# A fused attention and ternary feed-forward block: the scaled copy of v, by GpSimd or by ScalarE

**Profile.** How to read it: one execution, slowest core, us unless ns; L and a number is a source line. 1 busy time by engine, 2 the same in 40 slices (tenths; PEclk the granted TensorE clock), 3 DMA queues, 4 the chain that set the end, 5 groups by cost and what they waited for, 6 DMA issues and landing times.

```text
span 345.8 us, 6053 instructions
## 1 busy us (share of the span) xinstructions
PE 287.4 (83%) x1983; PEld 161.9 (47%) x1996; DVE 271.4 (78%) x518; ACT 240.9 (70%) x348; POOL 210.3 (61%) x383
## 2 busy tenths in 40 slices
PE   0037697289997989999899989998999989999994
PEld 0024354155544654565456534654466535644341
DVE  4689769299999899988998899879866773488441
ACT  1827679459996787886778677786774687668820
POOL 8070236237526882889378946786478935876880
PEclk9999999789998999999999999999999999999999
DMA  4999999992296349742994099508912403041646
GB/s 163 299 184 337 206 271 216 209 246 97 64 220 84 63 92 238 128 94 44 218 196 93 10 183 193 135 31 168 168 34 60 91 2 63 0 123 42 101 80 174
DMA packets 112623, 46.84 MB, mean 135 GB/s; under 512 B 103761, under 2 KB 103761, under 8 KB 112081
## 3 DMA queue, kind: packets, MB, share of 16 engines
q1 hardware_dynamic: 112592, 46.46, 62.8%
HBM read 17.05 MB, written 4.19 MB: 61 GB/s over the span
## 4 chain that ended last, share of the span: by engine, by line
DVE 35%; PE 29%; issue 9%; POOL 9%; SPq 8%; DMA 7%; ACT 3%; POOLq 0%; DVEq 0%; ACTq 0%
PE ps_q L1090 8%; DVE neg_max L1537 7%; PE ps_f L1178 6%; SPq L338 6%; DMA v_in<-in_ctx 4%; DVE amax_h L1627 4%; PE ps_s L1075 3%; PE ps_f L1159 3%; DVE bn_y L1578 2%; DVE k_src L1527 2%; PE ps_f L1104 2%; DVE q_src L1483 2%; DVE bn_q L1461 2%; ACT pT L816 2%; POOL pT L574 2%
## 5 line engine op out<-in xcount | busy, mean ns | idle before, releaser
L816 ACT ACTIVATE pT<-ps_s,exp_scale 128x768 f32<-128x768 f32 x64 | 57.6, 900 | 34.1 <-PE ps_s L1076 33.5
L574 POOL TENSOR_SCALAR_AFFINE_SELECT pT<-pT 128x256 f32<-128x256 f32 x128 | 51.8, 431 | 45.2 <-ACT pT L816 43.1
L1537 DVE TENSOR_REDUCE neg_max<-ps_s 128x6 f32<-128x768 f32 x64 | 60.6, 951 | 16.4 <-PE ps_s L1052 16.3
L1159 PE MATMUL ps_f<-w_sign,yT 128*128 128x512 f16 x256 | 65.8, 379 | 4.9 <-ACT yT L776 3.5
L1090 PE MATMUL ps_q<-pT,v_aug 128*64 128x256 f32 (+1 forms) x512 | 56.4, 347 | 2.5 <-POOL pT L574 2.3
L798 ACT ACTIVATE h<-ps_f,dq_y 128x512 f32<-128x512 f32 x64 | 43.4, 686 | 19.1 <-PE ps_f L1161 16.2
L1047 PE MATMUL ps_s<-k_stack,q_stack 96*128 96x128 f16 x128 | 30.3, 236 | 23.9 <-DMA k_stack<-k_src 12.6
L1178 PE MATMUL ps_f<-w_sign,hT 128*128 128x512 f16 x192 | 44.7, 379 | 0.0
L1090 PEld LDWEIGHTS ps_q<-pT,v_aug 128*64 128x64 f32 x512 | 32.2, 140 | 24.0 <-issue 10.5
L1627 DVE TENSOR_REDUCE amax_h<-h 128x1 f32<-128x1024 f32 x32 | 38.0, 1211 | 2.7 <-ACT h L798 2.6
L1052 PE MATMUL ps_s<-mask,ident_b 128*128 128x256 bf16 x128 | 38.5, 301 | 0.0
(11 more groups left out here) (128 smaller groups left out, 568.1 us busy)
## 6 DMA issues: line engine op xcount, KB each, us to landing
x_in<-in_x SPq DMA_DIRECT2D x8, 512.0 KB, 4.4
v_in<-in_ctx SPq DMA_DIRECT2D x8, 512.0 KB, 5.0
out_y<-y_out SPq DMA_DIRECT2D x16, 256.0 KB, 2.3
h<-in_w1T SPq DMA_DIRECT2D x2, 1024.0 KB, 7.7
h<-in_w2T SPq DMA_DIRECT2D x2, 1024.0 KB, 9.6
h_int<-in_w1T SPq DMA_DIRECT2D x1, 1024.0 KB, 8.0
hT<-in_w1T SPq DMA_DIRECT2D x1, 1024.0 KB, 6.1
h_int<-in_w2T SPq DMA_DIRECT2D x1, 1024.0 KB, 9.5
```

The costliest lines, as they stand in the source:

```text
L574: last = pool.affine_select(out=diag, in_=diag, pattern=[[0, 2], [1, P]], compare_op=ALU.is_ge, fill=0.0, base=0, channel_multiplier=-1)
L816: act.activation(pT[p % 4][:], ps_s[0][:, :, 0:CAUSAL], ACT.Exp, scale=exp_scale[n % 2][:]).then_inc(exp_done, 1)
L1159: pe.matmul(ps_f[k % 2][:, :], yT[:, c, t, :], w1_sign[:, c, cols], start=c == 0, stop=False)
L1537: dve.tensor_reduce(neg_max[:, :, 2 * p:2 * p + 2].rearrange("p s h -> p h s"), bank[:, :, 0:CAUSAL].rearrange("p h (s k) -> p h s k", k=P ...
```

**Timings so far.**

| | before |
|---|---|
| median of 3 runs | 346.2 us |
| profiled execution, own time | 347.89 us |
| its span | 345.8 us |
| TensorE busy | 287.4 us (83%) |
| VectorE busy | 271.4 us (78%) |
| ScalarE busy | 240.9 us (70%) |
| GpSimd busy | 210.3 us (61%) |
| mean granted TensorE clock | 0.984 |

**Task.**

```python
x = x + tanh(g_xattn) * mha(layernorm(x), ctx, ctx)          # 16 heads of 32, causal softmax
x = x + tanh(g_ffn) * ffn(layernorm(x), w1, b1, w2, b2)      # 512 -> 2048 -> 512
def bit_linear(x, w, b):
    x = simple_rms_norm(x)
    x_q = round_to_127_levels_per_row(x)
    return x_q @ (sign(w) * mean(abs(w))).T + b
ffn = lambda x: bit_linear(gelu(bit_linear(x, w1, b1)), w2, b2)
```

**Patch.** The eight scaled copies of v move from GpSimd's program to ScalarE's. The GpSimd instruction multiplies by the gate and adds zero; the ScalarE instruction is an activation Copy with the gate as its scale. The places are: after tanh for n = 0, behind the last `keep_oT` of sequence 0 for n = 1, and between the second and the third piece of gelu for n = 2 to 7. `sum_weights` on ScalarE gets a wait on the load of its weights.

```diff
-            def copy_v(n):                       # gpsimd
-                pool.wait_ge(v_loaded[n % 2], 16 * (n // 2 + 1))
-                if n == 0:
-                    pool.wait_ge(consts_made, 6)
-                    pool.wait_ge(tanh_done, 1)
-                else:
-                    pool.wait_ge(pv_ready, PAIRS * n)
-                pool.tensor_scalar(v_aug[:, :, :, 0:HD], v_in[n % 2][:], tanhs[:, 0:1], 0.0,
-                                   ALU.mult, ALU.add).then_inc(v_ready, 1)
...
+            def copy_v(n):                       # scalar
+                act.wait_ge(v_loaded[n % 2], 16 * (n // 2 + 1))
+                if n == 0:
+                    act.wait_ge(consts_made, 6)
+                    act.wait_ge(tanh_done, 1)
+                else:
+                    act.wait_ge(pv_ready, PAIRS * n)
+                act.activation(v_aug[:, :, :, 0:HD], v_in[n % 2][:], ACT.Copy,
+                               scale=tanhs[:, 0:1]).then_inc(v_ready, 1)
...
             def sum_weights(piece):
                 at = piece % WB
+                act.wait_ge(w_loaded[at], 16 * (piece // WB + 1))
...
             tanh()
+            copy_v(0)
             take_weights(0)
...
             keep_oT(0, 7)
+            copy_v(1)
             sign_weights(4)
...
             gelu(0, 0)
             gelu(0, 1)
+            copy_v(2)
             k_high(3)
             turn_y(0, 1)
...
                 gelu(f, 0)
                 gelu(f, 1)
+                copy_v(n)                        # n = 3 to 6, f = n - 2
                 turn_y(f, 1)
...
             gelu(5, 1)
+            copy_v(7)
             turn_y(5, 1)
```

More of the change, by code:

```diff
@@ L592, in _ @@
             clear()
-            copy_v(0)
             mask_probs(0, 0)
@@ L604, in _ @@
             mask_probs(0, 7)
-            copy_v(1)
             mask_probs(1, 0)
@@ L621, in _ @@
             add_b2(0)
-            copy_v(2)
             add_residual(1, 2)
@@ L650, in _ @@
                 f = n - 2
-                copy_v(n)
                 rms_gain(f, 0)
@@ L678, in _ @@
             add_b2(5)
-            copy_v(7)
             gain_of_y(6)
```

**Predicted.** In the repeated rounds the chain of waits was taken to run through VectorE, the copy on GpSimd bounding nothing. The sum 1.2 + 0.1 - 0.5 = +0.8 us gave 347.0 us, range 345.7 to 348.2 us.

**Effect.** Run time went up by 1.0%.

| | before | after |
|---|---|---|
| median | 346.05 us (4 runs) | 349.12 us (4 runs, 348.62 to 351.4) |
| ratio after / before | | 1.010, 95% interval 1.006 to 1.0141 |
| profiled execution, own time | 347.89 us | 348.62 us |
| its span | 345.8 us | 346.6 us |
| VectorE busy | 271.4 us | 273.1 us (79%) |

The change makes the kernel 3.07 us slower. Only 0.8 us of that shows between the two profiled executions, because the execution profiled of the kernel before was a long one for its kernel (347.89 us against a median of 346.05) and the one profiled after was the shortest of its four.

What follows compares the result with a forecast made beforehand.

Steps and rivals of the forecast that it cites:

- Round n = 2: Loads for sequence 4: v moves 3.3 us, x behind it lands late for VectorE's statistics; 1.2 us of new waiting.
- The start: Copies for n = 0 and 1, ahead of the later rounds: the prediction's sum has no term for them.
- VectorE's relief: Four repeated rounds: VectorE's two key subtractions run faster without the copy on GpSimd, 0.13 us a round, 0.5 us over four.
- ScalarE's cost in those rounds: Four repeated rounds: the copy, about 1.05 us, delays the third gelu about 1 us; the delay is gone by the sixth.
- The end: Last round, n = 7: ScalarE has less slack there, so the copy costs 0.1 us.

**Why the prediction was wrong.**

The main cause of the outcome is the one that was named, mis-sized. The kernel became 3.07 us slower (349.12 against 346.05 us), and the larger part is one late load in one round. The load of v for sequence 4 waits for the copy of n = 2. On ScalarE that copy stands behind two gelus, so the load starts late, and the load of x behind it on the same queue lands 1.68 us after VectorE is ready for it. With that copy alone on ScalarE the kernel was 0.6% (0.26 to 0.94%), 2.3 us by the medians, slower; with all eight on ScalarE and the two loads swapped it was 346.47 us against 346.65 us.

The prediction forecast +0.8 us as 1.2 for round n = 2, plus 0.1 for the end, minus 0.5 for VectorE. Point by point:

- Round n = 2, "1.2 us of new waiting, and nothing behind it has slack". The mechanism was right and the term too small, by about 1 us. The queue issued v and x 0.02 and 0.43 us behind the copy, as close as expected. The x took 4.80 us to land, 0.3 us more than the 4.5 us taken, and VectorE was ready 4.62 us behind the end of the second gelu and not 4.87 us. That makes the wait 1.68 us. In the traces of the kernels before and after, the stretch around the wait grew by 1.70 us, so the wait went through in full. With this copy alone moved, the kernel lost 2.3 us by the medians: in its trace the wait was 1.93 us, TensorE's granted clock was 0.61, 0.50 and 0.50 from 106 to 112 us where the kernel before had 0.50, 0.65 and 1.00, and the stretch grew by 2.43 us. The prediction had no term for the clock; how much of the loss it is over many launches is not shown.
- The start, which the prediction left out of the sum. This miss is as large: forecast at nothing, it cost about 1 us. With only the first two copies moved the kernel took 346.80 us against 345.75 us, 0.42% (0.14 to 0.70%) more. Where this 1 us goes is not settled. The traces cannot show it: ahead of 96 us they differ by up to 4.8 us among the eight, with no order by where these two copies are made.
- VectorE's relief, "0.13 us a round, 0.5 us over four". It does not exist. The key subtractions take 1.88 us after the change and took 1.87 us before. What is beside them in both traces is GpSimd's residual addition, which stayed; with GpSimd idle the same pair took 1.41 us. The overlap with the copy had cost the copy and not VectorE: beside the pair it took 1.56 us, without the pair 1.12 us. And it ran beside the pair in three of the four rounds only: the rows that the prediction took for round n = 3 are of round n = 4, and the copy for n = 3 started after the pair (at 130.46 us, the pair ending at 130.35 us), which took 1.88 us all the same. The Trainium skill, page "GPSIMD Engine Reference", section "1. Specifications", says that GpSimd shares its SBUF interfaces with VectorE and contends with VectorE instructions that have two SBUF inputs; these have two, and the 1.87 us beside the addition fits. From VectorE's fourth row maximum of sequence 3 to its last of sequence 7, the five traces with these four copies on ScalarE take 158.46 to 158.54 us, and the three with them on GpSimd 158.35 (the kernel before), 158.52 and 158.56 us. So these four copies cost and bring nothing that can be told.
- ScalarE's cost in those rounds, "by the sixth gelu the delay is gone". Right: the copy takes 1.14 us and not 1.05, and ScalarE still idles 0.29 us ahead of the sixth gelu, waiting for TensorE (0.39 us before). The Trainium skill, page "ScalarE: Activation LUTs", section "What ACT_TABLE_LOAD costs", prices an activation by its elements and adds about 93 ns for each operand that is a pointer to one value per partition. The trace agrees: this copy has such a scale and takes 0.09 us more than the square pass of the same 1,024 columns, though the two differ in output type as well.
- The end, estimated at 0.1 us. It is 0.2 us: in the round of n = 7, VectorE's maximum over a half of h (281.41 us before, 282.13 after) starts 0.20 or 0.21 us later, measured from the row maximum 7 us ahead of it, in all five traces with that copy on ScalarE, and not later in the two changed kernels with it on GpSimd. The span ends 71.3 to 71.4 us after that row maximum in the five, and 71.1 us after it in the three others.

The forecast of slower held, but its 0.8 us was a quarter of what came, and 348.2 us as the upper end was 0.9 us short.

**What to carry to other kernels.**

When an instruction moves to another engine, list who waits for its semaphore and what stands behind those waiters in program order. Here a load that nobody needed early held back one that somebody did, and issuing the needed load first took the cost away. What a wait costs can differ from its length: with a wait of 1.68 us the stretch here grew by 1.70 us, with one of 1.93 us and a longer clock drop by 2.43 us. So price a round by several traces with and without the wait. And a sum that leaves out a stretch because nothing seems to wait there should carry it in its range.

**What the runs showed of the hardware.**

- TensorE's granted clock fell to its lower level (0.50, that is 1.2 of 2.4 GHz) after stretches in which it was little busy: in one trace 0.49 us of work in 104 to 106 us, then 0.61, 0.50 and 0.50. It does not fall each time: after 0.42 us of work in 102 to 104 us (the first two copies on ScalarE) it was 0.88, 0.50 and 0.77, and after 0.42 us of work in 106 to 108 us (n = 2 put back on GpSimd) it stayed at 1.00.
- Two instructions of GpSimd and VectorE both take longer side by side, and which one does can differ: VectorE's key pair took 1.87 us beside a GpSimd addition and a GpSimd copy, 1.88 us beside the addition alone, and 1.41 us with GpSimd idle. The copy took 1.56 us beside the pair (at 165.84, 201.92 and 237.99 us) and 1.12 us in the other rounds.
- Executions of the same instructions can be 3.3 us apart at 96 us: five kernels that do the same up to about 90 us reach VectorE's last row maximum of sequence 2 at 94.90, 95.04, 95.09, 96.95 and 98.17 us. Each later round, from the last row maximum of one sequence to that of the next (sequences 3 to 7), then has the same length within 0.1 us in all eight traces. So a difference in the repeated rounds is read well from one trace, and one in the start is not.
